# Another order of the jobs ahead of the attention loop, and W_qr loaded in four pieces

### What does this kernel compute?

```
x = x + self_attention(layernorm(x))          # one head of width 256
x = x + cross_attention(layernorm(x), ctx)    # 16 heads over 1601 latent rows
x = x + ffn(layernorm(x))                     # 16 experts, top 2, and a shared one

# cross attention
q_big  = (h @ Wq.T) w_kc_q          kv_rope = ctx * cos + rotate_half(ctx) * sin
q_r    = q_big @ W_qr               k_r     = kv_rope @ W_kr
attn   = softmax(q_r k_r^T)         out     = ((attn @ kv_rope) w_kc_kv) @ Wo.T
```

### What was edited?

The two texts that order the jobs are rewritten. `early` now ends after QK.6, with the normalization of the first half (LN2.0) and one A in it; QK.7, the self attention of batches 2 and 3 and G.1 to G.3 stand in `late`, between the chunks M. QK.0 follows directly on the first transposes. W_qr comes in four transfers of two pairs of heads, with a semaphore each, and F.0, F.2, F.4 and F.6 each wait for their own.

```diff
-        names = ["x0", "x1", "consts", "wqkv", "bias", "wout", "wkr", "wkckv", "wqr", "gate", "rope"]
-        names += [f"wkcq{i}" for i in range(4)] + [f"wq{i}" for i in range(4)] + [f"wo{i}" for i in range(4)]
+        names = ["x0", "x1", "consts", "wqkv", "bias", "wout", "wkr", "wkckv", "gate", "rope"]
+        names += [f"wkcq{i}" for i in range(4)] + [f"wq{i}" for i in range(4)] + [f"wqr{i}" for i in range(4)] + [f"wo{i}" for i in range(4)]
...
-        early = """LN1.0 LE1.0 F.0 F.1 LT1.0 LT1.1 LN1.1 F.2 LE1.1 F.3 QK.0 QK.1 QK.2 QK.3 LT1.2 V.0 LT1.3 S.0 V.1 S.1
-                   QK.4 QK.5 N.0 T.0 QK.6 N.1 T.1 C.0 QK.7 C.1 V.2 O.0 S.2 O.1 N.2 S.3 V.3 N.3 T.2 F.4 F.5 T.3 C.2
-                   K.0 G.0 C.3 F.6 K.1 O.2 F.7 K.2 O.3 LN2.0 G.1 K.3 A.0 LE2.0 G.2"""
-        late = """G.3 LN2.1 LT2.0 LT2.1 LE2.1 QP.0 A.1 M.0 A.2 M.1 M.2 A.3 M.3 M.4 W.0 M.5 M.6 LT2.2 M.7 W.1 M.8 M.9 LT2.3
-                  M.10 M.11 W.2 M.12 M.13 W.3 M.14 M.15 MX.0 MT.0 MR.0 QP.1"""
+        early = """LN1.0 LE1.0 F.0 F.1 LT1.0 LT1.1 LN1.1 QK.0 LE1.1 QK.1 QK.2 QK.3 F.2 V.0 F.3 S.0 LT1.2 V.1 LT1.3 S.1
+                   QK.4 F.4 N.0 T.0 F.5 N.1 T.1 C.0 K.0 C.1 F.6 O.0 K.1 F.7 O.1 K.2 G.0 LN2.0 K.3 QK.5 LE2.0 A.0 QK.6"""
+        late = """QK.7 LT2.0 V.2 LT2.1 S.2 QP.0 V.3 S.3 M.0 N.2 G.1 M.1 T.2 M.2 N.3 A.1 M.3 T.3 C.2 M.4 G.2 M.5 C.3 O.2 M.6
+                  A.2 M.7 O.3 LN2.1 G.3 M.8 LE2.1 M.9 A.3 LT2.2 M.10 W.0 M.11 LT2.3 M.12 M.13 W.1 M.14 M.15 W.2 MX.0
+                  MT.0 W.3 MR.0 QP.1"""
...
-            load("wqr", wqr_sb[:, :, :], wqr)
+            load("wqr0", wqr_sb[:, 0:2, :], wqr[:, 0:2, :])
             load("wqkv", wqkv_sb[:, :, :], wqkv)
             load("x1", x_sb[:, 4:8, :], x[:, 4:8, :])
+            load("wqr1", wqr_sb[:, 2:4, :], wqr[:, 2:4, :])
...
             load("rope", kcos[:, :, :, :], rope)
+            for i in range(2, 4):
+                load(f"wqr{i}", wqr_sb[:, 2 * i:2 * i + 2, :], wqr[:, 2 * i:2 * i + 2, :])
...
                     if i == 0:
                         arrived(pe, "wkr")
-                        arrived(pe, "wqr")
                     u, t = divmod(i, 2)
+                    if t == 0:
+                        arrived(pe, f"wqr{u}")
```

### What does the profiler show before the change?

The page is one execution under the profiler, slowest core; times in us unless marked ns, Lnnn a source line. Parts: engine busy times, 40 slices in busy tenths (PEclk is TensorE's granted clock), DMA queues, the critical chain, the costliest instruction groups (busy, mean ns, idle before and its releaser), DMA issues.

```text
span 950.8 us, 12008 instructions
## 1 busy us (share of the span) xinstructions
PE 920.3 (97%) x4284; PEld 542.7 (57%) x4284; DVE 561.5 (59%) x756; ACT 426.1 (45%) x770; POOL 428.6 (45%) x192
## 2 busy tenths in 40 slices
PE   6999899999999999999999999999999999999997
PEld 3787444444444444444444444443678777777776
DVE  4356567677677677677677677672355444444444
ACT  2333345555445555445555445545135333333332
POOL 5000096575596575596575585487211212121110
PEclk9997799999999999999999999999999999999999
DMA  9320000000000000000000000000111111111111
GB/s 290 91 90 1 19 1 1 1 0 1 19 1 1 0 1 1 19 1 1 1 1 1 1 1 0 1 1 1 39 39 39 40 58 39 58 39 58 39 39 45
DMA packets 8526, 25.59 MB, mean 27 GB/s; under 512 B 1312, under 2 KB 1696, under 8 KB 8480
## 3 DMA queue, kind: packets, MB, share of 16 engines
q1 hardware_dynamic: 8480, 24.99, 8.3%
HBM read 23.87 MB, written 1.05 MB: 26 GB/s over the span
## 4 chain that ended last, share of the span: by engine, by line
PE 92%; DVE 4%; ACT 3%; issue 1%; DMA 0%; ACTq 0%; DVEq 0%
PE ps L396 20%; PE ps L630 14%; PE ps L381 13%; PE ps L384 9%; PE ps L426 8%; PE ps L654 8%; PE ps L412 3%; PE ps L598 3%; PE ps L642 2%; PE ps L472 2%; ACT big L760 2%; PE ps L440 1%; DVE mxp L1097 1%; PE ps L368 1%; PE ps L539 1%
## 5 line engine op out<-in xcount | busy, mean ns | idle before, releaser
L760 ACT ACTIVATE big<-ps 128x512 f32<-128x512 f32 (+1 forms) x416 | 225.4, 593 | 229.2 <-PE ps L384 225.3
L1097 DVE TENSOR_REDUCE mxp<-ps 128x1 f32<-128x804 f32 x256 | 246.7, 991 | 114.2 <-PE ps L428 113.8
L999 POOL TENSOR_TENSOR big<-big 128x1024 f32<-128x1024 f32 x96 | 252.2, 2627 | 46.4 <-ACT big L760 40.3
L396 PE MATMUL ps<-big,kvn 128*64 128x512 f32 (+1 forms) x832 | 203.9, 608 | 0.0
L381 PE MATMUL ps<-arr 128*128 128x512 f32 (+1 forms) x416 | 186.6, 448 | 8.0 <-ACT big L760 8.0
L384 PE MATMUL ps<-arr 128*128 128x512 f32 (+1 forms) x416 | 165.1, 397 | 0.0
L630 PE MATMUL ps<-arr 128*128 128x512 f32 x600 | 146.1, 392 | 0.3 <-issue 0.2
L1032 POOL TENSOR_TENSOR arr<-big,arr 128x768 fp32r<-128x768 f32 x25 | 45.8, 1834 | 203.3 <-ACT arr L872 203.3
L995 POOL TENSOR_TENSOR big<-big 128x1024 f32<-128x1024 f32 x16 | 38.1, 2383 | 218.0 <-ACT big L760 218.0
L381 PEld LDWEIGHTS ps<-arr 128*128 128x128 f32 (+1 forms) x416 | 76.7, 184 | 84.0 <-ACT big L760 43.7
L630 PEld LDWEIGHTS ps<-arr 128*128 128x128 f32 x600 | 109.5, 188 | 21.6 <-issue 0.4
(11 more groups left out here) (137 smaller groups left out, 832.8 us busy)
## 6 DMA issues: line engine op xcount, KB each, us to landing
big<-in_ffw SPq DMA_DIRECT2D x25, 448.0 KB, 3.2
big<-in_wq SPq DMA_DIRECT2D x4, 512.0 KB, 18.5
big<-in_wo SPq DMA_DIRECT2D x4, 512.0 KB, 5.8
kraw<-in_ctxk SPq DMA_DIRECT2D x4, 416.0 KB, 3.3
big<-in_wkcq SPq DMA_DIRECT2D x4, 384.0 KB, 17.1
x_sb<-in_x SPq DMA_DIRECT2D x2, 512.0 KB, 6.6
out<-x_sb SPq DMA_DIRECT2D x4, 256.0 KB, 2.1
kcos<-in_rope SPq DMA_DIRECT2D x1, 832.0 KB, 11.9
```

Source lines behind the costliest of these rows:

```text
L396: last = mm(ps[64 * r:64 * r + 64, 2, :], kvn[0:m, (g // UNITS) % 2, kt, :], probs[0:m, n % 4, r * 512:r * 512 + 512], start=kt == 0, stop ...
L760: acts(probs[0:m, n % 4, half * 512:half * 512 + 512], ps[0:m, half, :], ACT.Exp).then_inc(s_exp, 1)
L999: nc.gpsimd.tensor_tensor(accP, accP, probs[:, n % 4, :], ALU.add).then_inc(s_addP, 1)
L1097: V.reduce_max(mxp[:, t, half:half + 1], ps[:, 4 + 2 * half:6 + 2 * half, 0:CW], AX.XY).then_inc(s_mrd, 1)
```

### How fast was the old version?

| what | before |
|---|---|
| median of 3 runs | 947.73 us (945.69 to 957.32) |
| the profiled execution's own time | 952.61 us |
| its span | 950.8 us |
| TensorE busy | 920.3 us (97%) |
| VectorE busy | 561.5 us (59%) |
| ScalarE busy | 426.1 us (45%) |
| GpSimd busy | 428.6 us (45%) |
| TensorE's share of the chain of waits | 92% |
| mean granted TensorE clock | 0.987 |
| first scores of the attention loop (L381) | 107.03 us |

### What happened to the run time?

Change in run time: +0.73%.

The changed kernel takes 955.1 us, the median of 20 executions (952.97 to 956.97). The kernel before took 946.71 us on the same chip, the median of 20 (944.72 to 957.32). The ratio is 1.0073 with a 95% interval of 1.0053 to 1.0093: the change costs about 0.7%, some 8.4 us by the medians.

What follows compares the result with a forecast made beforehand. The prediction took TensorE to bound the kernel (92% of the span). Of 19 us of loss (15 low clock, 4 waits) about 5 come back, after new waits of 2 and 2.5 us and a remaining fall of 7: 943 us, range 935 to 950.

Steps and rivals of the forecast that it cites:

- The kernel before loses about 15 us to the low clock, plus 4 us of waits, and 5 us of it come back: Ahead of the steady loop: about 15 us lost at 1.2 GHz, some 4 us in waits; about 5 of 19 us return.
- TensorE stays dense among the chunks: Among the maximum chunks: about 39 us of TensorE work beside 16 reductions of 1 us should keep TensorE dense.
- The second half's LayerNorm makes TensorE wait 2 us: Ahead of the second half's transposes: LayerNorm takes 4.7 us after 1.4 us of adds, TensorE has 4.2 us: 2 us wait.
- The wait for ScalarE's copies of the next queries stays: At the next queries: the wait for ScalarE's copies stays; no size was given.
- About 2.5 us more of waiting at the end of the reductions: On VectorE: the last eight reductions queue behind the second half's LayerNorm, about 2.5 us more.
- One fall of the clock remains and costs some 7 us: Ahead of the steady loop: one fall of TensorE to its lower clock remains, some 7 us.
- W_qr in four pieces costs nothing: At the start: the W_qr pieces cost nothing, as the first is smaller and the normalization sets the start.
- The rival, a low clock that comes earlier and stays through the chunks, 957 us: Among the chunks: new stalls bring the low clock earlier and keep it, 10 us lost, 957 us; no chance of its own.

### Why was the prediction wrong?

The main cause of the loss: the new order makes TensorE wait twice for VectorE among the chunks, 1.16 us and 2.08 us, and behind each wait TensorE runs at 1.2 GHz, 17 us in all in the profiled execution. Two moves take this out. With the softmax normalization of batch 2 (N.2) moved ahead of the first queries on VectorE the kernel took 949.94 us instead of 955.1 us. With the second half's transposes (LT2.2, LT2.3) moved behind the chunks as well it took 946.36 us, at a mean clock of 0.996 or more in all ten executions: the time of the kernel before (ratio 0.9993, 0.9972 to 1.0015). Each time the stretch of low clock went together with its wait.

- *The kernel before loses about 15 us to the low clock, plus 4 us of waits, and 5 us of it come back.* This is the step that failed. The 15 us take three windows of 10 us as wholly at 1.2 GHz; a granted clock of 0.66 means 6.8 us of each, so about 20 us in the three and 10 us lost. Above all they were read from a profiled execution of 952.61 us, 8.0 us above the fastest one at a mean clock of 1.000 (944.59 us), while the 5 us were taken off the median, 947.73 us. With the old order and W_qr in pieces, one execution was profiled at 944.71 us: its granted clock was 1.00 in the same windows, and its first scores started at 101.62 us, not 107.03 us. Over 20 executions the median of the kernel before is 946.71 us, 2.1 us above that fastest one. So a usual execution had about 2 us of low clock to win back, and not 15. The profiled execution's own time, 4.9 us above the median of the three measured times, hinted at it before the change.
- *TensorE stays dense among the chunks.* It failed too. All 20 executions of the changed kernel had a mean clock of 0.989 to 0.993, and in the profiled one the clock fell behind the waits of 1.16 and 2.08 us. The Trainium skill, in "TensorE: Matmul & The Clock Gate", section "A second HAM failure mode: psum-queue depth-cycling", reports of another kernel that frequent short waits between groups of matmuls made the clock go back and forth. The trace of the changed kernel fits that: no wait from the chunks' start to the first scores exceeded 2.08 us, and the clock fell twice. The 39 us of work beside the reductions were also too many: QK.7, V and S of batches 2 and 3, the first two LT2 and the first queries stand in `late`, but ahead of the first chunk. In the trace without low clock (both moves made) the chunks span 32 us.
- *The second half's LayerNorm makes TensorE wait 2 us.* Right: 2.08 us. The 4.7 us from its first statistics to its end were also found, and the wait went when the LayerNorm or its transposes were moved.
- *The wait for ScalarE's copies of the next queries stays.* Right: 1.57 us after the change, 1.56 us before.
- *About 2.5 us more of waiting at the end of the reductions.* Too large for the changed kernel: 0.57 us ahead of the transposed maximum, where the kernel before waited 1.56 us. At the low clock the chunks came so late that VectorE itself waited for them three times (1.54, 0.68 and 0.98 us). With both moves made and the clock high, the chunks and the maximum waited 1.01, 0.45, 0.18 and 0.53 us for VectorE, 2.2 us in all.
- *One fall of the clock remains and costs some 7 us.* The 7 us are time lost, as the sum closes only so. Two falls came, with 17.2 us at 1.2 GHz, which lose at most 8.6 us (an estimate, half of that). So the size was near, and the number of falls wrong. The first follows a wait that the sum didn't have: the transposes T.2 of batch 2's probabilities wait for N.2. N.2 stood on VectorE behind the low part of the first queries, which waits 3.42 us for ScalarE. With N.2 ahead of it, the wait and that stretch of low clock were gone, and the time was 5.2 us less.
- *Left out of the sum: the joints, where matmuls of 64 rows meet others.* The new order breaks the chunks from 9 groups into 13, and two of three pairs of F into single ones. With ten groups and two more pairs of F, beside N.2 sooner, the kernel took 947.55 us against 949.94 us, so the joints are worth up to 2.4 us.
- *W_qr in four pieces costs nothing.* Right: 946.63 us with the pieces alone, ratio 1.001 (0.9979 to 1.004). The first transposes started at 11.47 us with them and at 11.48 us without, as the normalization ends then.
- *The rival, a low clock that comes earlier and stays through the chunks, 957 us,* told the direction. That 955.1 us lies near its price is in part luck: the low clock came earlier (at about 74 us instead of 83 us in the two profiles), but it didn't stay. TensorE was back at 2.4 GHz from about 81 to 98 us.

What stays when the clock doesn't fall: with both moves made, executions at a mean clock of 1.000 took 946.05 to 946.44 us, those of the kernel before 944.59 to 945.17 us. The medians are equal all the same, because the kernel before falls to the low clock in many of its executions (13 of 23 had a mean clock below 0.997) and the mended order in few (one of ten). These 1 to 2 us fit the joints and the opening, where QK.0 waits 0.78 us for ScalarE's copy, but no run takes the two apart. With F.2 and F.3 alone put back ahead of QK.0 (and W_qr's second piece loaded sooner for them) the kernel took 955.24 us, no gain; a further stretch of low clock followed the first scores there.

What stays open is why the clock falls in one execution and not in the next of the same kernel, and so whether a wait brings the fall by itself. A wait isn't needed for it: with the last steps of batch 3 and the LayerNorm behind them moved ahead of G.2 the clock was at 0.59 in a window of 10 us that TensorE was busy throughout. That kernel took 954.65 us, with executions from 950.33 to 959.04 us.

### What carries over to other kernels?

Before a loss is read from a profile, set the profiled execution's own time beside the median: a stretch of low clock in an execution that is 0.5% slower than the median need not be a loss of the usual one, and then no change can win it back. When jobs of several engines share one ordered list, look for each engine at what stands ahead of a moved job and waits for a third engine: here VectorE's wait for ScalarE held up a normalization that TensorE needed. Where the order decides whether TensorE keeps its clock, compare the granted clock of many executions and not of one.

### What did the runs show of the hardware?

The clock of the same kernel differs from execution to execution: before the change 944.59 us at a mean granted clock of 1.000 and 956.74 us at 0.984. The low clock nearly doubles the time of a job that TensorE bounds: in the trace before, the sixteen matmuls of an A behind a chunk took 3.60 us against 1.93 us.

In these runs TensorE fell to the low clock behind a wait of 0.35 us, and once some 10 us after the last wait (0.24 us). It kept the high one past a wait of 1.55 us (the transposed maximum, with the old order).

A joint between chunks, whose matmuls have 64 rows, and jobs of 128 rows cost about 0.2 us each way: a chunk took 0.38 us behind other work and 0.18 us behind a chunk, and the job behind it 1.93 us instead of 1.73 us. The Trainium skill, in "TensorEngine Tiling (Array Packing)", section "Key Properties", says that changing the tiling mode drains TensorE. The 0.2 us fit that; the trace shows the time and not the drain itself.
